# Attention and gated MLP on one core: the value turns spread over the tile, the second unit ahead of the mask, a free step between the value products

## The chip, the cores and the metric
The kernel runs on one core of a Trainium2 chip. The time is that of one execution on the device in microseconds (us); before the change the median of three runs is 2157.17 us (2156.26 to 2157.37). The profile is of one more execution, 2158.44 us. The engines are TensorE (PE), VectorE (DVE), ScalarE (ACT), GpSimd (POOL) and SyncE (SP), which issues the DMAs. Each takes its instructions in the order in which they were written, and waits at semaphores.

## The reference
```
x  = (4, 512, 1024) float32              # 2048 tokens
xn = layernorm(x)
q, k, v = xn @ Wq.T + bq, xn @ Wk.T + bk, xn @ Wv.T + bv     # 32 heads of 32, for each token
s  = einsum('bshd,bsgd->bshg', q, k) / sqrt(32)              # head against head, within a token
p  = softmax(where(s > 0.001, s, -inf))                      # over the last axis, 32 heads
a  = einsum('bshg,bsgd->bshd', p, v) @ Wo.T + bo
f  = (silu(xn @ Wg.T) * (xn @ Wu.T)) @ Wd.T   # int4 weights with a scale for each 128 inputs, 3584 wide
out = x + a + f
```
Attention is between the 32 heads of one token, so a tile of 128 tokens needs no other tile.

## The kernel before
Float32 values are split in a high and a low float16 part, and products are taken of the parts. The first part turns and splits Wq, Wk, Wv. Then the attention runs over 16 tiles of 128 tokens; the last of them shares its time with the output projection, and the MLP follows in tiles of 128 of its 3584 inner columns. The change touches the attention tiles alone.

In one round of the loop (`tile_2(i)` on each engine) there are 24 steps (`QUARTERS`). In each step TensorE does a quarter of a unit of the projection of tile i: `project(i, s)`, 6 matmuls of 512 columns. Four quarters are a unit (512 of the 3 x 1024 columns of q, k, v); six units are a tile. A unit goes from TensorE to VectorE (`unit_copy`, L992, with the bias), to ScalarE (`unit_part`, L768, high parts) and to GpSimd (`unit_part`, L1174, low parts), always listed at the fourth step of the unit (3, 7, 11 ...).

Behind the quarter a step does what the table STEPS (L228) lists for it. R0 to R3 are the turns of the queries of tile i, in blocks of eight transposes (L513), T4 to T7 the turns of the values of tile i - 1 (`batch`). They use two banks alternately, and the even blocks are copied out by ScalarE (`batch_copy`, L774), the odd ones by VectorE (L999). A block waits until the block before it in its bank was copied: L511, `wait_pos(pe, batch_out[m % 2], j * 4 + m // 2)`. So R0 of tile i waits for ScalarE's copies of all the even blocks of tile i - 1, T6 among them. R0 also waits for unit 1's low parts (L509). S0 to S3 are the scores of tile i - 1 (L529), copied out by ScalarE (L784); V0 to V3 the products of the probabilities and the values (L546), whose high parts ScalarE writes (L807) and whose low parts VectorE writes (L1028); V2 waits for V0's low parts and V3 for V1's. X is the split of the next tile's x (L756 on ScalarE, L975 on VectorE).

The line below STEPS says in which step the other work stands in each engine's list: the statistics and the norm of x, the shift by the row maximum (VectorE, L1006 and L1010), the exponentials (ScalarE, L790), the mask and the sum (VectorE, L1014 and L1017), the division (VectorE, L1021 and L1023), and the probabilities' split (P_AT: eight copies by ScalarE, L798, then eight differences by GpSimd, L1174), behind which SyncE transposes them by DMA (L1340). Within a step VectorE takes the unit's copy first, then the listed work of STEPS, then the softmax; ScalarE takes the listed work first, then the exponentials, the probabilities and the unit's parts. The order by which all of it is issued is that of these tables and nothing else.

Of the kernel before, what the change touches and what calls it, by code (L numbers as in the profile page):

```python
# [41 lines left out]
def build(nc, x_in, Wq, bq, Wk, bk, Wv, bv, Wo, bo, gate_q, gate_s, up_q, up_s, down_q, down_s, out):  # L42
# [26 lines left out]
    with ExitStack() as whole:  # L69
# [144 lines left out]
        def anchor(eng):  # L214
# [10 lines left out]

        STEPS = [["S0"], ["S1"], ["S2"], ["S3"], ["X", "T4"], ["T5"], ["T6"], ["T7"], [], [], [], [], ["R0"], ["R1"],  # L228
                 ["R2"], ["R3"], [], ["V0"], ["V1"], ["V2"], ["V3"], [], [], []]
        QUARTERS = len(STEPS)  # L230

        STATS_AT, ROOT_AT, NORM_AT, SHIFT_AT, EXP_AT, MASK_AT, DIVIDE_AT, P_AT = 0, 2, 2, 3, 4, 5, 6, 8

        LAST_UNITS = (QUARTERS - 2) // 2

# [29 lines left out]
        def steps_of(i, s):  # L265

            for name in STEPS[s]:
                kind, n = name[0], int(name[1:] or 0)
# [1233 lines left out]
```

How the kernel before makes its waits and increments, by code:

```python
        def wait_pos(eng, s, value):  # L292
            if not isinstance(value, int) or value > 0:
                eng.wait_ge(s, value)
# [175 lines left out]
        @block.tensor  # L471
        def _(pe):
            mm, turn = nc.tensor.matmul, nc.tensor.transpose
            pe.wait_ge(const_ready, 2)
            def weights(w):
                pe.wait_ge(w_loaded[w % 4], rows_landed(w))
                wait_pos(pe, w_hi, w - 2)
                wait_pos(pe, w_lo, w - 2)
                for k in range(KT):
                    last = turn(weight_pair(w)[:, k * P:(k + 1) * P], w_rows[:, w % 4, k * P:(k + 1) * P],
                                ident32[:])
                last.then_inc(w_turned, 1)
# [2 lines left out]
            def project(i, s):  # L488
                u, ks = s // 4, range(2 * (s % 4), 2 * (s % 4) + 2)
                if s == 0:
                    pe.wait_ge(x_turned, i * 16 + 16)
                if s % 4 == 0:
                    wait_pos(pe, unit_copied, i * 6 + (u - 1))
# [9 lines left out]
            def batch(j, m):  # L505
                mat = batch_matrix(m)
                if m % 4 == 0:
                    pe.wait_ge(unit_lo, j * 6 + (2 * mat + 2))
                wait_pos(pe, batch_out[m % 2], j * 4 + m // 2)
                for n in range(8):
                    last = turn(batch_bank(m)[:, n * P:(n + 1) * P], stacks[:, mat, 8 * (m % 4) + n, :], ident16[:])
                last.then_inc(batch_done, 1)
# [165 lines left out]
            pe.wait_ge(proj_out, 4 * KT)
            pe.wait_ge(ctx_lo, TT * 4)
```

## Time and profile before
| | us |
|---|---|
| median of three runs | 2157.17 |
| profiled execution | 2158.44 |
| its span, first to last instruction | 2156.5 |
| TensorE busy | 2034.0 |
| VectorE, ScalarE, GpSimd busy | 1581.5, 1253.2, 1348.5 |

The attention tiles lie between about 79 and 722 us, the last tile with the output projection up to about 800, the MLP behind it. Times in rows are from the start of the span. A row of the timeline has start, duration, engine, line and operation, then output <- input, shapes and count, and in brackets the engine's idle time before it with what ended it.

### The profile page before, as it was taken

Reading aid. Unit: us, or ns where it says so; the run is one execution under the profiler, and the core shown is the slowest. Engines: PE = TensorE matmul, PEld = TensorE weight load, DVE = VectorE, ACT = ScalarE, POOL = GpSimd, SP = SyncE. Lnnn points to the kernel's source line nnn. Section 1 sums busy time; section 2 is a strip of 40 time slices with the busy share of each in tenths; the row PEclk is TensorE's granted clock in tenths of the full one; section 3 lists DMA queues with packets and bytes.
Section 4 is the critical chain, followed back from the end, with each engine's and each line's share of the span. In section 5 each row is a group of like instructions: output and inputs, shape, how many; then the busy total and the mean of one; then the engine's idle time right before and its main releaser. Section 6 shows DMA issues by size and latency. Waiting matters only on the chain. (4 is left out here: it accounts for less than half of the span.)

```text
span 2156.5 us, 36938 instructions
## 1 busy us (share of the span) xinstructions
PE 2034.0 (94%) x10880; PEld 973.1 (45%) x10880; DVE 1581.5 (73%) x1584; ACT 1253.2 (58%) x2017; POOL 1348.5 (63%) x769
## 2 busy tenths in 40 slices
PE   8899899989999899989999999999999999999996
PEld 5454445544554444424444444444444444444444
DVE  5565656565656420099999999899989998999897
ACT  4577666766676531226566665666566656565653
POOL 1344454445444200018888888888888888888886
PEclk9999999999999999999999999999999999999998
DMA  8354345444533536211122122112211221122118
GB/s 289 86 118 94 88 93 118 90 88 94 120 88 69 147 93 235 59 44 50 49 66 55 49 58 62 51 49 68 59 44 49 68 58 44 49 68 58 44 25 317
DMA packets 330006, 185.97 MB, mean 86 GB/s; under 512 B 269168, under 2 KB 306032, under 8 KB 329968
## 3 DMA queue, kind: packets, MB, share of 16 engines
q1 hardware_dynamic: 329968, 185.46, 33.0%
q8 instruction: 24, 0.39, 0.1%
q14 instruction: 14, 0.11, 0.0%
HBM read 96.29 MB, written 25.17 MB: 56 GB/s over the span
## 5 line engine op out<-in xcount | busy, mean ns | idle before, releaser
L644 PE MATMUL banks<-xt,lower 128*128 128x512 f16 x3584 | 861.7, 379 | 29.9 <-ACT lower L895 16.2
L1212 POOL TENSOR_TENSOR acc<-acc,lower 128x1024 f32<-128x1024 f32 x327 | 772.0, 2366 | 175.2 <-ACT lower L922 175.2
L922 ACT ACTIVATE lower<-banks,down_scale 128x512 f32<-128x512 f32 x654 | 413.8, 683 | 355.2 <-PE banks L669 263.6
L1099 DVE SCALAR_TENSOR_TENSOR lower<-banks,gate_scale,lower 128x1024 f32<-128x1024 f32 x392 | 479.2, 1277 | 146.2 <-PE banks L644 140.3
L644 PEld LDWEIGHTS banks<-xt,lower 128*128 128x128 f16 x3584 | 337.4, 98 | 486.5 <-DVE lower L1099 80.2
L499 PE MATMUL banks<-wt,xt_tile 128*128 128x512 f16 x2304 | 548.5, 383 | 4.2 <-ACT wt L743 2.6
L1099 DVE SCALAR_TENSOR_TENSOR lower<-banks,up_scale,lower 128x1024 f32<-128x1024 f32 x392 | 479.5, 1278 | 51.0 <-PE banks L644 44.9
L1174 POOL TENSOR_TENSOR stacks<-unit,stacks 128x512 f16<-128x512 f32 x192 | 247.0, 1307 | 375.9 <-ACT stacks L768 375.9
L669 PE MATMUL banks<-lower 128*128 (+1 forms) x1792 | 458.6, 380 | 4.6 <-DMA lower<-lower 4.4
L499 PEld LDWEIGHTS banks<-wt,xt_tile 128*128 (+1 forms) x2304 | 216.7, 99 | 220.1 <-issue 9.9
L669 PEld LDWEIGHTS banks<-lower 128*128 (+1 forms) x1792 | 175.4, 98 | 216.9 <-issue 17.1
L1218 POOL TENSOR_TENSOR lower<-lower 128x1024 f32<-128x1024 f32 x54 | 127.5, 2361 | 191.0 <-DVE lower L1099 191.0
L768 ACT ACTIVATE stacks<-unit 128x512 f16<-128x512 f32 x192 | 110.1, 621 | 131.6 <-DVE unit L992 128.8
L586 PE MATMUL banks<-lower 128*128 128x512 f16 x768 | 170.5, 382 | 3.4 <-ACT acc L820 2.6
L1028 DVE TENSOR_TENSOR ctx_parts<-banks,ctx_parts 32x256 f16<-32x256 f32 x256 | 107.4, 420 | 83.8 <-ACT ctx_parts L807 80.7
L1121 DVE SCALAR_TENSOR_TENSOR acc<-banks,down_scale,acc 128x1024 f32<-128x1024 f32 x106 | 135.6, 1279 | 22.3 <-PE banks L669 22.3
L999 DVE COPY turned<-banks 128x1024 f16<-128x1024 f16 x64 | 77.9, 1217 | 64.4 <-PE banks L513 64.4
L513 PE MATMUL banks<-ident,stacks 128*128 128x128 f16 x1024 | 80.3, 223 | 45.4 <-ACT turned L774 27.7
L807 ACT ACTIVATE ctx_parts<-banks 32x256 f16<-32x256 f32 x256 | 96.0, 375 | 45.1 <-PE banks L546 40.9
L1222 POOL TENSOR_TENSOR lower<-lower 128x1024 f32 (+1 forms) x54 | 115.5, 2139 | 2.1 <-ACT lower L909 2.1
L586 PEld LDWEIGHTS banks<-lower 128*128 128x128 f16 x768 | 74.8, 98 | 92.8 <-issue 6.5
L513 PEld LDWEIGHTS banks<-ident,stacks 128*128 128x128 f16 x1024 | 66.3, 100 | 86.9 <-ACT turned L774 34.8
(57 smaller groups left out, 1331.4 us busy)
## 6 DMA issues: line engine op xcount, KB each, us to landing
lower<-in_L_ffn_gate_q_dram SPq DMA_DIRECT2D x28, 512.0 KB, 3.6
lower<-in_L_ffn_up_q_dram SPq DMA_DIRECT2D x28, 512.0 KB, 4.4
lower<-in_L_ffn_down_q_dram SPq DMA_DIRECT2D x28, 512.0 KB, 3.9
x_tile<-in_L_attn_x_dram SPq DMA_DIRECT2D x16, 512.0 KB, 3.6
xt_scratch<-xt_tile SPq DMA_DIRECT2D x16, 512.0 KB, 2.8
ctx_scratch<-ctx_parts SPq DMA_DIRECT2D x64, 128.0 KB, 2.1
lower<-ctx_scratch SPq DMA_DIRECT2D x4, 2048.0 KB, 9.3
xt<-xt_scratch SPq DMA_DIRECT2D x4, 2048.0 KB, 15.6
```

The lines of the kernel that those rows point to most:

```text
L499: last = mm(psum[:, u % 2, :], xt_tile[:, :, :].rearrange("p a b -> p (a b)")[:, bass.ds(at, P)], wt[:, u // 2, wp, k, (u % 2) * BANK:(u % ...
L513: last = turn(batch_bank(m)[:, n * P:(n + 1) * P], stacks[:, mat, 8 * (m % 4) + n, :], ident16[:])
L586: last = mm(psum[:, output_bank(n), :], wo_t[:, wp, k, ho * P:(ho + 1) * P], ctx_t[c % 2][:, :, cp, k, :], start=(k == 0 and m == 0), stop ...
L644: last = mm(psum[:, 2 * (slot % 3) + c, :], gu_t[:, mat, g, :], xt[:, (2 * half + c) * CT:(2 * half + c + 1) * CT, part, g, :], start=(par ...
L669: last = mm(psum[:, bank, :], weights[:, bass.ds((t % 2) * (KT * P) + ho * P, P)], h_flat[:, bass.ds(at, BANK)], start=(part == HI), stop= ...
L922: run(down_tmp[:, buffer, c * BANK:(c + 1) * BANK], psum[:, 6 + c, :], ACT.Copy, scale=scale)\
L1099: v.scalar_tensor_tensor(out=acc_of[:, half, :], in0=gu_pair(slot % 3), scalar=scale[:, :, :].rearrange("p t k -> p (t k)")[:, bass.ds(t * ...
L1121: v.scalar_tensor_tensor(out=acc[:, half, ho, :], in0=gu_pair(slot % 3), scalar=down_scale[:, :, :].rearrange("p h t -> p (h t)")[:, bass. ...
L1174: return g.tensor_tensor(dst, src, hi, ALU.subtract)
L1212: g.tensor_tensor(acc[:, half, ho, :], acc[:, half, ho, :], down_tmp[:, buffer, :], ALU.add).then_inc(down_added, 1)
L1218: g.tensor_tensor(h_sb[:, half, :], h_sb[:, half, :], u_acc[:, half, :], ALU.mult).then_inc(h_done, 1)
L1222: g.tensor_tensor(h_part(t, half, LO), h_sb[:, half, :], h_part(t, half, HI), ALU.subtract)\
```

## The change
The four value turns T4 to T7 stood in steps 4 to 7 and now stand in 5, 6, 9 and 10. The exponentials go from step 4 to 5, the mask from step 5 to 7, where it stands behind the second unit's copy in VectorE's list, and the division from 6 to 7. The probabilities stay in step 8. V0 and V1 go one step ahead, and step 18 is free between V1 and V2.
```diff
-        STEPS = [["S0"], ["S1"], ["S2"], ["S3"], ["X", "T4"], ["T5"], ["T6"], ["T7"], [], [], [], [], ["R0"], ["R1"],
-                 ["R2"], ["R3"], [], ["V0"], ["V1"], ["V2"], ["V3"], [], [], []]
+        STEPS = [["S0"], ["S1"], ["S2"], ["S3"], ["X"], ["T4"], ["T5"], [], [], ["T6"], ["T7"], [], ["R0"], ["R1"],
+                 ["R2"], ["R3"], ["V0"], ["V1"], [], ["V2"], ["V3"], [], [], []]
         QUARTERS = len(STEPS)
 
-        STATS_AT, ROOT_AT, NORM_AT, SHIFT_AT, EXP_AT, MASK_AT, DIVIDE_AT, P_AT = 0, 2, 2, 3, 4, 5, 6, 8
+        STATS_AT, ROOT_AT, NORM_AT, SHIFT_AT, EXP_AT, MASK_AT, DIVIDE_AT, P_AT = 0, 2, 2, 3, 5, 7, 7, 8
```

## Rows read from the trace of the kernel before

**Rows 1.** The page's first part: busy us, share of the span, instructions.
```profile
PE 2034.0 (94%) x10880; PEld 973.1 (45%) x10880; DVE 1581.5 (73%) x1584; ACT 1253.2 (58%) x2017; POOL 1348.5 (63%) x769
```
**Rows 2.** Waits, 130 to 690 us: waiting engine and line <- awaited: us in total, times, longest.
```profile
PE banks L513 <- ACT turned L774: 25.6, 13, 2.0
...
PE banks L513 <- POOL stacks L1174: 11.1, 13, 1.2
...
PE banks L546 <- DVE ctx_parts L1028: 5.6, 13, 0.4
...
PE banks L513 <- DVE turned L999: 3.9, 8, 0.5
```
**Rows 3.** Timeline, TensorE in one tile: T4, T5, T6, quarters, R0, V1, V2, next S0.
```profile
300.20 0.61 PE L513 MATMUL banks<-ident,stacks 128*128 128x128 f16 x8
...
301.94 0.61 PE L513 MATMUL banks<-ident,stacks 128*128 128x128 f16 x8
...
305.81 0.62 PE L513 MATMUL banks<-ident,stacks 128*128 128x128 f16 x8 [1.97 <-ACT turned L774]
...
308.66 6.64 PE L499 MATMUL banks<-wt,xt_tile 128*128 128x512 f16 x30
...
316.55 0.62 PE L513 MATMUL banks<-ident,stacks 128*128 128x128 f16 x8 [1.24 <-POOL stacks L1174]
...
326.56 0.61 PE L546 MATMUL banks<-probs_t,turned 128*128 128x128 f16 x8
...
328.89 0.62 PE L546 MATMUL banks<-probs_t,turned 128*128 128x128 f16 x8 [0.43 <-DVE ctx_parts L1028]
...
336.28 0.61 PE L529 MATMUL banks<-turned 128*128 128x128 f16 x8
```
**Rows 4.** The other engines in that tile, and line L975 in all tiles (ns min/median/max).
```profile
304.73 1.02 ACT L774 ACTIVATE turned<-banks 128x1024 f16<-128x1024 f16 x1
...
306.94 1.21 DVE L999 COPY turned<-banks 128x1024 f16<-128x1024 f16 x1
...
308.16 1.22 DVE L1014 SCALAR_TENSOR_TENSOR p_c<-s_c,p_c 128x1024 f32<-128x1024 f32 x1
...
311.06 1.22 DVE L1023 TENSOR_TENSOR p_c<-p_c,sums 128x1024 f32<-128x1024 f32 x1
312.20 0.68 DVE L992 SCALAR_TENSOR_TENSOR unit<-banks,bias_qkv 128x512 f32<-128x512 f32 x1
...
313.97 2.54 ACT L798 ACTIVATE p_stack<-p_c 128x256 f16<-128x256 f32 x8
...
314.14 2.27 POOL L1174 TENSOR_TENSOR stacks<-unit,stacks 128x512 f16<-128x512 f32 x2 [6.11 <-ACT stacks L768]
...
L975 DVE TENSOR_TENSOR x_parts<-x_tile,x_parts x16: 1225/2176/2176, 8.3 to 649.4; 128x1024 f16<-128x1024 f32 x16
```
**Rows 5.** Timeline, ScalarE from V2 to the next copies of the scores.
```profile
329.55 1.53 ACT L807 ACTIVATE ctx_parts<-banks 32x256 f16<-32x256 f32 x4 [0.81 <-PE banks L546]
...
331.35 1.15 ACT L768 ACTIVATE stacks<-unit 128x512 f16<-128x512 f32 x2 [0.26 <-DVE unit L992]
...
337.74 4.66 ACT L784 ACTIVATE s_c<-banks 32x256 f32<-32x256 f32 x12
```
**Rows 6.** Timeline, TensorE behind its two long stands, in the weights' part and near the end.
```profile
58.45 2.10 PE L499 MATMUL banks<-wt,xt_tile 128*128 128x512 f16 x6 [2.56 <-ACT wt L743]
...
2106.32 1.16 PE L669 MATMUL banks<-lower 128*128 128x512 f16 x4 [4.41 <-DMA lower<-lower]
```
**Rows 7.** Slices of 2 us: busy us of PE, PEld, DVE, ACT, POOL; granted clock; DMA share; GB/s.
```profile
350.00:352.00 2.00, 2.00 (x7) 0.64 (x5) 1.99 (x3) 1.99 (x3) 1.10 (x1) 0.50 0.07 16
...
2106.00:2108.00 2.00, 1.68 (x6) 0.71 (x7) 1.94 (x3) 1.66 (x2) 0.00 (x0) 0.78 0.76 221
2108.00:2110.00 2.00, 2.00 (x6) 0.76 (x5) 1.13 (x1) 1.37 (x2) 0.00 (x0) 0.50 1.02 373
2110.00:2112.00 2.00, 2.00 (x10) 0.83 (x8) 1.19 (x1) 0.68 (x2) 1.93 (x1) 0.87 1.02 403
```

## The prediction
> **What bounds the kernel now.** I read the page first: TensorE is busy for 94% of the span [rows 1], and the change touches only the attention tiles, so the question is what holds TensorE inside one of them. The list of waits for the stretch of twelve and a half tiles (130 to 690 us) names all of it: turns of the values that wait for a ScalarE copy, turns of the queries that wait for a GpSimd part, value products that wait for VectorE, turns that wait for VectorE's copy [rows 2]. A tile repeats every 43.07 us (scores of head block 0 at 293.22 and, 43.06 later, at 336.28; 101.30 to 661.08 for the first query turn holds 13 such periods). In the timeline of one tile [rows 3] the reader can place the waits. A block of eight turns plus one quarter of the projection takes 1.74 us when nothing waits (T4 at 300.20, T5 at 301.94); a quarter alone is 6 of the 30 matmuls in 6.5 us, 1.30. T6 comes 3.87 after T5, so 2.13 late; T7 (0.45 ahead of the thirty matmuls at 308.66) is 0.66 late; from T7 to R0 it is 8.34 where 0.45 + 5 x 1.30 = 6.95 would do, 1.39 late; V2 comes 2.33 after V1, 0.59 late. Together 4.77 us a tile.
>
> But TensorE is not what sets the 43.07. With 4.77 us of slack it is pulled along by a chain that closes on itself through the other engines, and that is what I follow:
> (a) The copies of the scores out start at 294.68 (one period before 337.74, [rows 5]) and lead over the norm of x, the shift and the exponentials to the mask at 308.16, the division at 311.06, the second unit's copy at 312.20, its GpSimd part at 314.14, whose end at 316.41 releases R0 at 316.55 [rows 3, 4]. That is 21.87 us.
> (b) From R0 TensorE goes through R1 to R3, V0, V1 to V2 at 328.89; V2's high parts on ScalarE at 329.55, a gap of 0.27, unit 4's parts at 331.35, V3's high and low parts, unit 5's copy and parts, and the next scores out at 337.74 [rows 5]: 8.85 after V2.
>
> **The change, part by part.** No instruction is added or removed; their order in each engine's queue changes. I keep the anchor 294.68 and the durations of the rows.
>
> T4 and T5 one step later, T6 and T7 three: T4 needs no new wait. T5's turns would be done near 304.3; VectorE only comes to its copy at 306.94 anyway, behind the low part of x. T6 now comes at 307.9, after T4's copy, which ScalarE ended at 305.75; T7 at 309.6, after T5's copy, which ended at 308.15 [rows 4]. Both waits (2.13 and 0.66) go. By themselves they gain nothing, since the chain (a) does not go through them.
>
> The second unit ahead of the mask: its copy (0.69) goes at 308.07, right behind T5's copy, the mask to 308.68 instead of 308.16, so the division would start 0.52 late, at 311.58. Unit 1's high parts run on ScalarE at 308.80 to 309.95, its GpSimd part at 310.02 to 312.29 where it now has 314.14 to 316.41. So what holds R0 today is 4.1 us earlier: the edit does what it says.
>
> It has a price on VectorE. GpSimd's part now runs beside the division. The trace shows what that does: the low part of x took 1.23 in the one tile without a GpSimd operation beside it and 2.18 in the median [rows 4]. So the division, ready at 311.58, ends about 1.17 after 312.29, at 313.47, where unhindered it would end at 312.80. The bounds are 0 and 0.95 for that hold; I take 0.67. The Trainium skill, page "SBUF — State Buffer", section "Who interferes with whom", has the rule that a VectorE instruction with two inputs in SBUF and a GpSimd one that reads SBUF exclude each other, and the one that issued second waits for all of the other; by that rule the division waits, and the mask, which ends at 309.90, just escapes. The trace agrees (2.18 against 1.23).
>
> **Where the gain is lost.** T6 moves from step 6 to step 9, but the copies of the probabilities (P_AT) stay at step 8. T6's copy is ScalarE's, so it moves in ScalarE's queue from ahead of the eight probability copies to behind them, and these wait for the division. T6's turns are done by 308.5, but ScalarE stands at the probabilities until 313.5, copies them (2.54, the next operation starts 2.45 behind their start [rows 4]), and copies T6 at 315.97 to 316.98. R0 writes the bank that T6's copy reads and waits for it: R0 at 317.04, 0.49 later than now. TensorE, with its two early waits gone, arrives for R0 much sooner. By the loop below S0 comes 1.20 ahead of the scores out, so at 293.49, and twelve quarters of 1.30 and eight blocks of 0.44 behind it is 312.6. It stands there for 4.4 us in one piece, where it stood 2.13, 0.66 and 1.39.
>
> V0 and V1 one step earlier and a free step before V2: V2 stays at its place, 11.77 behind R0 if nothing waits; it was 12.34. V0 is 6.98 behind R0, its high parts 0.72 later and 1.55 long, its low parts 1.72: done 10.97 behind R0, 0.8 before V2 asks. The 0.59 goes, and as VectorE is through V1 sooner, so does the gap of 0.27 before unit 4's parts: V2 to scores out 8.58. Nothing is late next; V3 has 0.8 in hand too, and the next S0 follows V3 by 0.44 + 4 x 1.30 = 5.64, that is 19.15 behind R0. The probabilities' transposes start 2.3 earlier than now, so V0 does not wait for them.
>
> The sum of the loop without the clock: R0 22.36 behind the anchor (21.87 + 0.49), then 11.77 + 8.58: 42.71, against 43.07. That is -0.36 in each of 14 periods, +0.64 in the first tile and -0.86 from the last R0 to the end: -5.3 us.
>
> **The clock.** A stand of 4.4 us is long. Two stands of over 2.2 us, 2.56 at 58.45 and 4.41 at 2106.32 [rows 6], were both followed by half clock (1.2 instead of 2.4 GHz): the slices from 2106 on grant 0.78, 0.50, 0.87 [rows 7], that is 0.44 + 1.00 + 0.26 = 1.70 us of full clock lost, and the same three figures stand from 58 on. (The only other stands so long are in the loading of the first weights, and the clock fell there too.) Five of the 13 stands of 2.13 before T6 were followed by the same (the one at 348.88 by 0.81, 0.50, 0.83). Today these five cost nothing: they fall where TensorE has slack before R0 (in the tile of 348.88 R0 came 43.07 behind the one of 316.55 all the same). After the change the stand ends at R0, and from R0 to V2 TensorE is itself the chain. Bounds per tile: 1.70 above; below, if the clock falls half-way through the stand, 2.2 us of the low stretch (1.70 / 0.5 = 3.4 long) are spent standing, and 0.6 is lost. I take 1.5, nearest to the two long stands, which lost all 1.70. With 15 tiles: +22.5, bounds +9 and +25.5.
>
> The last tile (its steps run beside the output projection from 722 to 790): the four softmax operations stand in one block of 4.1 us in step 7, where they were spread over three steps, and the waits of T6 and T7 go. I see gains and losses of 1 to 2 us and take 0, bounds -2 and +2. All behind it is unchanged.
>
> Sum on the profiled execution (2156.5 of span, 2158.4 in all): 2158.4 - 5.3 + 22.5 = 2175.6. The median of the runs shown is 1.3 lower: 2174.
>
> **Rivals.**
> The clock costs nothing. For it: eight of 13 stands of 2.13 cost no clock. Against it: both stands of over 2.5 did. Time 2157.2 - 5.3 = 2152. It becomes "no change" once a tile loses 0.36 on the average.
> The division is not held and the mask neither: R0 0.67 earlier, the loop 42.04, the stand 3.7. The loop is then 1.03 shorter than now; a clock loss of 0.6 to 1.5 a tile makes 15 x (-0.43 to +0.47), 2151 to 2164; it is no gain from 1.0 lost a tile on.
> The change releases R0: if T6's copy did not bind (ScalarE gets the probabilities early enough), R0 would go at TensorE's arrival, some 4 us earlier, 15 x (3.9 + 0.6) = 67 us less waiting, 2090. Against it is the order of the queue: the copy is issued behind an instruction that waits for a division that cannot end before 312.8. It would need T6 in step 8 or less.
> The hold is dearer and the clock stays up: 0.95 instead of 0.67, and the mask held too by about 0.5: loop 43.5, +6, 2163.
>
> **Chances.** Forecast 0.68 (2165 to 2181), clock rival 0.12, division not held 0.08, R0 released 0.03, hold alone 0.09. A measurement of this kernel tells 0.2%, 4.3 us, from no change. Faster: the release, half of the clock rival and a third of the second, 0.12. Same: the other half, and another part of the second, 0.11. Slower: what is left, 0.77. The range takes in the partial clock losses and leaves the released case and most of the clock rival out: 2157 to 2181.
>
> **What would show it.** A wait of 4.4 us of TensorE before R0 in every tile, released by ScalarE's copy of T6, and no waits before T6 and T7. ScalarE's order: probabilities, then the copy. The division at 1.9 instead of 1.22, the mask at 1.22. No wait of V2. Granted clock in the attention tiles well below the 0.98 of now, near 0.96, with a low stretch behind each R0. A period of 44.2 between tiles. It is wrong if R0 goes without that wait, if the clock is as before, or if VectorE's low parts bind again.

## The result and the profile after
The changed kernel takes 2176.15 us (median of 4 runs, 2173.83 to 2179.71) against 2157.27 us (2156.26 to 2159.0): a ratio of 1.0088, 95% interval 1.0071 to 1.0106. It is slower by 0.9%, 2 us above the forecast of 2174. The profiled execution, the shortest of the four, took 2173.83 us with a span of 2171.9, 15.4 more than before.

The page's first part of the changed kernel shows nothing of it: the engines are as busy as in [rows 1].
```profile
PE 2037.7 (94%) x10880; PEld 981.2 (45%) x10880; DVE 1588.5 (73%) x1584; ACT 1255.5 (58%) x2017; POOL 1348.9 (62%) x769
```
The waits from 130 to 690 us do. Where [rows 2] had four kinds, TensorE now has one, released by ScalarE, 4.3 us long and 13 times; and ScalarE's probability copies wait for the division (L1023).
```profile
PE banks L513 <- ACT turned L774: 55.5, 13, 4.3
...
ACT p_stack L798 <- DVE p_c L1023: 46.1, 13, 3.5
```
The timeline of one tile answers to [rows 3, 4]: S3, T4, T5, T6, the second unit's copy, the mask, T7, GpSimd's part, the division, the probabilities, T6's copy, R0, R1, V2, the next S0 and the next scores out (start, duration, engine, line, operation).
```profile
302.02 0.61 PE L529 MATMUL banks<-turned 128*128 128x128 f16 x8
...
305.06 0.61 PE L513 MATMUL banks<-ident,stacks 128*128 128x128 f16 x8
...
306.80 0.61 PE L513 MATMUL banks<-ident,stacks 128*128 128x128 f16 x8
...
311.13 0.61 PE L513 MATMUL banks<-ident,stacks 128*128 128x128 f16 x8
...
311.41 0.67 DVE L992 SCALAR_TENSOR_TENSOR unit<-banks,bias_qkv 128x512 f32<-128x512 f32 x1
...
312.01 1.21 DVE L1014 SCALAR_TENSOR_TENSOR p_c<-s_c,p_c 128x1024 f32<-128x1024 f32 x1
...
312.87 0.61 PE L513 MATMUL banks<-ident,stacks 128*128 128x128 f16 x8
...
313.35 2.27 POOL L1174 TENSOR_TENSOR stacks<-unit,stacks 128x512 f16<-128x512 f32 x2 [1.98 <-ACT stacks L768]
...
314.89 1.80 DVE L1023 TENSOR_TENSOR p_c<-p_c,sums 128x1024 f32<-128x1024 f32 x1
...
316.81 2.56 ACT L798 ACTIVATE p_stack<-p_c 128x256 f16<-128x256 f32 x8 [3.54 <-DVE p_c L1023]
...
319.28 1.00 ACT L774 ACTIVATE turned<-banks 128x1024 f16<-128x1024 f16 x1
...
320.33 0.98 PE L513 MATMUL banks<-ident,stacks 128*128 128x128 f16 x8 [4.26 <-ACT turned L774]
...
323.67 0.70 PE L513 MATMUL banks<-ident,stacks 128*128 128x128 f16 x8
...
333.76 0.61 PE L546 MATMUL banks<-probs_t,turned 128*128 128x128 f16 x8
...
341.13 0.61 PE L529 MATMUL banks<-turned 128*128 128x128 f16 x8
...
342.37 4.66 ACT L784 ACTIVATE s_c<-banks 32x256 f32<-32x256 f32 x12
```
T6 and T7 no longer wait, and V2 has no wait either. GpSimd's part is done at 315.62, but R0 goes at 320.33, when ScalarE has copied T6, which it does behind the probabilities. R1 comes 3.34 behind R0 where 1.74 would do: the clock. The slices of 2 us (TensorE's busy time and instructions first, the granted clock third from the end) show it, as [rows 7] did:
```profile
318.00:320.00 2.00, 0.00 (x0) 0.00 (x0) 0.43 (x1) 2.00 (x6) 2.00 (x4) 1.00 0.00 0
320.00:322.00 2.00, 1.67 (x11) 1.12 (x12) 0.00 (x0) 1.89 (x4) 2.00 (x4) 0.61 0.84 162
322.00:324.00 2.00, 2.00 (x10) 0.90 (x9) 0.00 (x0) 0.46 (x1) 2.00 (x4) 0.54 1.03 192
324.00:326.00 2.00, 2.00 (x22) 1.29 (x20) 1.23 (x1) 0.00 (x0) 0.90 (x1) 1.00 1.01 209
```
That is 0.78 + 0.92 = 1.70 us of full clock lost behind this R0, and the like stands behind each of the 13 R0 from 143.04 to 675.12. The 12 periods between them take 532.08 us, 44.34 each. One period has no low stretch (time at half clock) at its start, the first:
```profile
100.38 0.61 PE L513 MATMUL banks<-ident,stacks 128*128 128x128 f16 x8 [2.77 <-ACT turned L774]
143.04 1.03 PE L513 MATMUL banks<-ident,stacks 128*128 128x128 f16 x8 [4.27 <-ACT turned L774]
```
42.66 us. So the loop itself is shorter than the 43.07 of before, and the clock adds 1.68.

### The profile page after: what moved, and what is told of

The parts are those of the page before. It is cut to its first block and busy times, and to the rows that moved or that the text cites. A ratio compares the mean times of both kernels' runs of the same rounds, so it can differ in the third digit from the quotient of the medians.

```text
span 2171.9 us, 36938 instructions
## 1 busy us (share of the span) xinstructions
PE 2037.7 (94%) x10880; PEld 981.2 (45%) x10880; DVE 1588.5 (73%) x1584; ACT 1255.5 (58%) x2017; POOL 1348.9 (62%) x769
## 5 line engine op out<-in xcount | busy, mean ns | idle before, releaser
L499 PE MATMUL banks<-wt,xt_tile 128*128 128x512 f16 x2304 | 557.8, 388 | 4.2 <-ACT wt L743 2.6
L586 PE MATMUL banks<-lower 128*128 128x512 f16 x768 | 170.8, 382 | 3.8 <-ACT acc L820 2.6
L1174 POOL TENSOR_TENSOR p_stack<-p_c,p_stack 128x256 f16<-128x256 f32 x128 | 81.0, 670 | 61.0 <-ACT p_stack L798 61.0
L586 PEld LDWEIGHTS banks<-lower 128*128 128x128 f16 x768 | 74.9, 98 | 93.7 <-issue 7.1
## 6 DMA issues: line engine op xcount, KB each, us to landing
xt<-xt_scratch SPq DMA_DIRECT2D x4, 2048.0 KB, 15.5
```

The costliest lines, as they stand in the source:

```text
L499: last = mm(psum[:, u % 2, :], xt_tile[:, :, :].rearrange("p a b -> p (a b)")[:, bass.ds(at, P)], wt[:, u // 2, wp, k, (u % 2) * BANK:(u % ...
L586: last = mm(psum[:, output_bank(n), :], wo_t[:, wp, k, ho * P:(ho + 1) * P], ctx_t[c % 2][:, :, cp, k, :], start=(k == 0 and m == 0), stop ...
L1174: return g.tensor_tensor(dst, src, hi, ALU.subtract)
```

## The experiments
All were timed beside the kernel before on the same chip; ratios are to it, with 95% intervals. Line numbers in rows of kernels with added lines are a few higher than the listing's.

**Is it the clock?** Ahead of R0, in its stand, TensorE does 18 matmuls that nobody uses.
```diff
                     for kind, n in steps_of(i, s):
+                        if kind == "R" and n == 0:
+                            pe.wait_ge(s_out, i * 4)
+                            for _ in range(18):
+                                mm(psum[:, 4, :], <a part of xt_tile>, wt[:, 0, HI, 0, 0:BANK], start=True, stop=True)
```


> The changed kernel with 18 extra matmuls of 512 columns (3.9 us at the full clock) that TensorE does ahead of each query turn R0, into a bank that nobody reads; the results are the same. They fill the stand of 4.3 us and release nothing. Theory (the stand costs by the half clock behind it, 1.7 us of work in each tile on the chain R0 to V2): the period falls from 44.34 to about 42.7, no low stretch behind R0, 2153 to 2158 us, 18 to 23 below the changed kernel. Rival (the clock is a bystander; the tile is long because of the order of the copies or the held division alone): the period stays at 44.3 or grows, 2176 us or more.


Measured: 2159.22 us (2157.28 to 2160.72, 10 runs), 1.0005 (0.9996 to 1.0015). The only edit adds 3.9 us of useless work to each tile, and the kernel is 17 us faster than without it. The timeline shows the filling (L605) and what is left of the stand:
```profile
353.27 4.05 PE L605 MATMUL banks<-wt,xt_tile 128*128 128x512 f16 x18
...
357.80 0.61 PE L513 MATMUL banks<-ident,stacks 128*128 128x128 f16 x8 [0.48 <-ACT turned L778]
...
359.53 0.61 PE L513 MATMUL banks<-ident,stacks 128*128 128x128 f16 x8
```
R1 follows R0 by 1.73 again, the period is 42.76 (315.04 to 357.80), and no slice between 90 and 720 us grants under 0.97. The rival falls. The time is 1 us above the band, though the period is as foreseen. The filling is longer than the stand in two of its 15 tiles: the changed kernel stood 2.77 before its first R0 and 1.63 before its last, and there R0 now comes 0.95 and 2.1 us later (25.44 from the first tile's turns at 75.83 to R0 at 101.27, where it was 24.49; 42.12 between the last two R0, where it was 41.72 with 1.7 of it the clock's). These 3 us are the price of the filling and not of the order. The runs of before were 1.2 higher in this comparison, too.

**Is it T6's copy behind the probabilities?** They go to step 9, where ScalarE's list has T6's copy first.
```diff
-        ... SHIFT_AT, EXP_AT, MASK_AT, DIVIDE_AT, P_AT = ... 3, 5, 7, 7, 8
+        ... SHIFT_AT, EXP_AT, MASK_AT, DIVIDE_AT, P_AT = ... 3, 5, 7, 7, 9
```


> The changed kernel with the probabilities' copies and differences (P_AT) in step 9, behind T6's copy in ScalarE's list, instead of step 8. Theory (R0 waits for T6's copy only because that copy stands behind the probabilities): R0 goes at TensorE's arrival, some 4 us earlier; the copy of R0 is now the one behind the probabilities, so R2 waits about 2 us; loop 40.4 to 41, 2120 to 2130 us. Rival (the division that GpSimd holds and the late mask are what costs, wherever the copy stands): at most 1 us a tile is gained, 2160 us or more.


Measured: 2118.22 us (2117.72 to 2120.32), 0.9817 (0.98 to 0.9833). One digit turns 0.9% slower into 1.8% faster. R0 no longer waits for ScalarE; R2 does, for R0's copy, as foreseen, and the period is 40.24:
```profile
302.37 0.62 PE L513 MATMUL banks<-ident,stacks 128*128 128x128 f16 x8 [1.57 <-ACT turned L774]
342.61 0.62 PE L513 MATMUL banks<-ident,stacks 128*128 128x128 f16 x8 [1.57 <-ACT turned L774]
```
R2's wait is 1.57 where about 2 was said, so the period is a little under the 40.4 to 41 of the expectation and the time 2 us below its band.

**The free step between the value products alone**, in the kernel before.
```diff
-                 ["R2"], ["R3"], [], ["V0"], ["V1"], ["V2"], ["V3"], [], [], []]
+                 ["R2"], ["R3"], ["V0"], ["V1"], [], ["V2"], ["V3"], [], [], []]
```


> The kernel before with V0 and V1 one step earlier and the free step between V1 and V2, nothing else of the change. Theory (the loop runs through R0, V2 and the next scores out): V2's wait of 0.59 and the gap of 0.27 go, 0.84 a tile, 2144 to 2148 us, the better figure if the half clock behind T6's stand stays free. Rival (TensorE or another chain sets the period, and V2's wait is slack like that of T6): 2157 us.


Measured: 2147.01 us (2145.02 to 2148.74), 0.9945 (0.9928 to 0.9961). R0 still waits for GpSimd as in [rows 3], V2 for nothing, and the period is 42.23 (271.62 to 313.85) where 43.07 - 0.84 was foreseen. The loop through the other engines is confirmed: a wait of 0.59 and the gap of 0.27 behind it, both on the loop, give 0.84.

**The value turns alone**, in the kernel before (T4 to T7 in steps 5, 6, 9, 10).
```diff
-        STEPS = [["S0"], ["S1"], ["S2"], ["S3"], ["X", "T4"], ["T5"], ["T6"], ["T7"], [], [], [], [], ["R0"], ["R1"],
+        STEPS = [["S0"], ["S1"], ["S2"], ["S3"], ["X"], ["T4"], ["T5"], [], [], ["T6"], ["T7"], [], ["R0"], ["R1"],
```


> The kernel before with only the value turns moved, T4 to T7 in steps 5, 6, 9, 10. Theory: T6's copy again stands behind the probabilities on ScalarE, and T5's copy now comes between mask and division on VectorE: the division ends near 313.5 instead of 312.3, R0 comes about 2 us late behind a stand near 4 us, with the half clock behind it: +3 to +4 us a tile, 2200 to 2215 us. Rival (the moved turns are harmless and the loss came from the mask behind the second unit's copy): 2157 us or less.


Measured: 2209.88 us (2209.71 to 2211.32), 1.0239 (1.0222 to 1.0256). The stand before R0 is 3.07 and behind it the matmuls run at half clock; the 13 periods from 103.04 to 709.29 take 46.63 each, between 46.0 and 47.6.
```profile
103.04 0.61 PE L513 MATMUL banks<-ident,stacks 128*128 128x128 f16 x8 [3.16 <-ACT turned L774]
...
241.79 1.03 PE L513 MATMUL banks<-ident,stacks 128*128 128x128 f16 x8 [3.07 <-ACT turned L774]
...
289.40 1.03 PE L513 MATMUL banks<-ident,stacks 128*128 128x128 f16 x8 [3.07 <-ACT turned L774]
...
709.29 1.03 PE L513 MATMUL banks<-ident,stacks 128*128 128x128 f16 x8 [3.07 <-ACT turned L774]
```
The period of 47.61 from 241.79 begins with a low stretch of twice the usual length: the slices from 240 to 248 grant 0.73, 0.50, 0.50 and 0.56, 3.4 us of full clock lost instead of 1.7. T6 still waits here, 0.44 for T4's copy, and T7 waits 1.46 for T5's copy, which VectorE does behind the mask; the mask takes 2.00 (at 230.69) beside a GpSimd part, where it took 1.22. The moved turns are the harmful part of the change, worth +51 us by themselves. The other two parts bring it back to +19.

**The softmax line alone**, in the kernel before.
```diff
-        STATS_AT, ROOT_AT, NORM_AT, SHIFT_AT, EXP_AT, MASK_AT, DIVIDE_AT, P_AT = 0, 2, 2, 3, 4, 5, 6, 8
+        STATS_AT, ROOT_AT, NORM_AT, SHIFT_AT, EXP_AT, MASK_AT, DIVIDE_AT, P_AT = 0, 2, 2, 3, 5, 7, 7, 8
```


> The kernel before with only the softmax line of the change (exponentials in 5, mask and division in 7, behind the second unit's copy); turns and products as before. Theory: unit 1's low parts come before TensorE's arrival, so R0's wait of 1.4 goes, but the division ends 2 to 3 us later (T7's copy and GpSimd's hold ahead of the mask), the probabilities with it, and R0's copy behind them makes R2 wait: within 1 us a tile of the kernel before, 2145 to 2165 us. Rival (the second unit's place by itself is worth all of R0's wait, 1.4 a tile): 2137 us.


Measured: 2156.98 us (2154.99 to 2159.59, 10 runs), 0.9995 (0.9985 to 1.0004). R0's wait is gone and R2's (0.32) has come, and T6's and V2's stay: the time of the rival, 2137, is not reached.
```profile
303.56 0.62 PE L513 MATMUL banks<-ident,stacks 128*128 128x128 f16 x8 [1.95 <-ACT turned L774]
...
316.86 0.62 PE L513 MATMUL banks<-ident,stacks 128*128 128x128 f16 x8 [0.32 <-ACT turned L774]
...
360.01 0.62 PE L513 MATMUL banks<-ident,stacks 128*128 128x128 f16 x8 [0.32 <-ACT turned L774]
...
402.14 0.62 PE L513 MATMUL banks<-ident,stacks 128*128 128x128 f16 x8 [0.32 <-ACT turned L774]
```
The time hides that the loop became shorter. From 360.01 to 402.14 it is 42.13, 0.94 less than before, which is R0's wait of 1.25 less R2's of 0.32. From 316.86 to 360.01 it is 43.15, for behind T6's stand at 345.69 the clock falls (346 to 348 at 0.50), and with R0's wait gone 1.0 of that lands on the loop. The last tile has more half clock than before as well (718 to 726 and 752 to 756).

**The same edit, once T6's copy is out of the way.** From the kernel with the probabilities in step 9, mask and division go back ahead of the second unit's copy.
```diff
-        ... EXP_AT, MASK_AT, DIVIDE_AT, P_AT = ... 5, 7, 7, 9
+        ... EXP_AT, MASK_AT, DIVIDE_AT, P_AT = ... 5, 6, 6, 9
```


> The kernel of the experiment with the probabilities in step 9, with mask and division in step 6, ahead of the second unit's copy, as in the kernel before. It asks what that edit is worth once T6's copy is out of the way. Theory: the division ends 1.2 earlier and unhindered, 1.22 instead of 1.80, but unit 1's parts come 4 us later and push T6's copy and then the probabilities on ScalarE: R0 about 2 and R2 about 1.8 later, period near 42, 2140 to 2147 us. Rival (GpSimd's hold on the division is what matters): the period falls below 40.2, under 2118 us.


Measured: 2168.2 us (2167.11 to 2168.81), 1.0043 (1.0026 to 1.006): a miss by 20 us, of the rival by more. The bare period was right: 42.22 from 361.40 to 403.62. But nine of the twelve periods from 143.60 to 665.30 are 43.89 long, and these begin with a low stretch. I had left out a wait: the quarter of step 12 writes the bank of unit 1 (L495), so it waits 1.5 for the unit's copy, and R0 2.1 more behind it, and behind the two stands the clock falls again.
```profile
317.50 0.62 PE L513 MATMUL banks<-ident,stacks 128*128 128x128 f16 x8 [2.13 <-POOL stacks L1174]
317.96 2.09 PE L499 MATMUL banks<-wt,xt_tile 128*128 128x512 f16 x6
...
357.79 1.47 PE L499 MATMUL banks<-wt,xt_tile 128*128 128x512 f16 x6 [1.50 <-DVE unit L992]
361.40 0.62 PE L513 MATMUL banks<-ident,stacks 128*128 128x128 f16 x8 [2.13 <-POOL stacks L1174]
...
361.85 1.46 PE L499 MATMUL banks<-wt,xt_tile 128*128 128x512 f16 x6
```
The six matmuls behind R0 took 2.09 in one tile and 1.46 in the next; 43.89 - 42.22 = 1.67 is the price of one low stretch, within one execution. The placing of the second unit, worth nothing in the time of the kernel before, is worth 50 us here (2168.2 to 2118.2): 1.98 in each of 14 periods (42.22 to 40.24), some 28 us, and nine low stretches of 1.67, 15 us; the rest lies ahead of these periods and behind them.

**What holds R2?** With the probabilities in step 9, unit 2's high parts go behind R0's copy in ScalarE's list.
```diff
-                    if s % 4 == 3 and projects(i):
+                    if s % 4 == 3 and s != 11 and projects(i):
                         unit_part(i, s // 4)
+                    if s == 12 and projects(i):
+                        unit_part(i, 2)
```


> The kernel with the probabilities in step 9, and unit 2's high parts on ScalarE behind R0's copy (step 12) instead of ahead of it. Theory (R2's wait of 2.0 is the copy of R0 behind probabilities and unit 2's parts): R2's wait falls by about 1.0, period 39.2, 2102 to 2106 us. Rival (the period is now held elsewhere): 2118 us.


Measured: 2105.79 us (2104.72 to 2106.66), 0.9755 (0.9739 to 0.9771), period 39.20 (298.65 to 337.85), R2's wait 0.53 instead of 1.57.

**And the last two quarters of the probabilities behind R0's copy too.**
```diff
                     if s == P_AT:
-                        for q in range(4):
+                        for q in range(2):
                             prob_hi(i - 1, q)
+                    if s == 12:
+                        for q in range(2, 4):
+                            prob_hi(i - 1, q)
```


> As the one with unit 2's parts behind R0's copy, and the last two quarters of the probabilities' copies behind R0's copy too. Theory: no wait of TensorE is left in a tile, the period is TensorE's own 24 x 1.30 + 16 x 0.44 = 38.3, 2088 to 2094 us, clock 1.00 in the tiles. Rival (a chain through the other engines closes before that): a period of 38.8 or more with a new wait, 2098 us or more.


Measured: 2095.85 us (2093.0 to 2096.64), 0.9706 (0.9689 to 0.9722), the best version: 2.9% under the kernel before. TensorE's waits for ScalarE are gone from the tiles, a period is 38.50 (R1 of two tiles):
```profile
292.69 0.62 PE L513 MATMUL banks<-ident,stacks 128*128 128x128 f16 x8
...
331.19 0.62 PE L513 MATMUL banks<-ident,stacks 128*128 128x128 f16 x8
```
0.2 more than TensorE's own 38.3, since R1 comes 0.24 late behind T7's copy by VectorE. The time is 2 us above the band; the last tile now begins with a low stretch of 10 us (658 to 669, 5 us of full clock lost), which I had not foreseen.

**The held division.** The changed kernel with 15 filling matmuls, and GpSimd's part of unit 1 made to wait until the division is done.
```diff
             def unit_part(i, u):
+                if u == 1 and not (isinstance(i, int) and i == 0):
+                    pool.wait_ge(norm_done, i)
                 pool.wait_ge(unit_hi, i * 6 + (u + 1))
```


> The changed kernel with 15 filling matmuls ahead of R0 (clock kept up, 3.2 us, ending before R0's release) and, in GpSimd's list, a wait for the division ahead of unit 1's low parts, so that the two do not run side by side; the results are the same. Theory (GpSimd's part holds the division for 0.6 and this is passed on to R0): division 1.22 instead of 1.80, the probabilities, T6's copy and R0 0.58 earlier, period 42.2 against 42.76 with the filling matmuls alone; unit 1's parts end near 2.3 behind the division, before R0. 2149 to 2152 us. Rival (R0 is released by something that does not come from the division, or GpSimd's part now comes too late): 2159 us or more.


Measured: 2149.32 us (2147.88 to 2151.99), 0.9961 (0.9947 to 0.9975). The group of divisions now takes 1225 ns each, where the changed kernel had a median of 1803:
```profile
L1027 DVE TENSOR_TENSOR p_c<-p_c,sums 128x1024 f32<-128x1024 f32 x16 | 19.6, 1225 | 0.5
```
```profile
L1023 DVE TENSOR_TENSOR p_c<-p_c,sums x16: 1227/1803/1807, 94.9 to 768.6; 128x1024 f32<-128x1024 f32 x16
```
(the first of the experiment, mean ns; the second of the changed kernel, ns min/median/max). The period is 42.18 (270.00 to 312.18), 0.58 less than with the 18 filling matmuls alone: all of the hold was passed on to R0.

**Did the half clock cost the kernel before anything?** Nine filling matmuls ahead of T6, in its stand.
```diff
+                        if kind == "T" and n == 6 and projects(i):
+                            pe.wait_ge(s_out, (i - 1) * 4 + 3)
+                            for _ in range(9):
+                                mm(psum[:, 4, :], <a part of xt_tile>, wt[:, 0, HI, 0, 0:BANK], start=True, stop=True)
```


> The kernel before with 9 filling matmuls (1.95 us) ahead of T6 in its stand of 2.13. It asks whether the half clock behind five of the 13 stands costs the kernel before anything. Theory (it falls into the slack ahead of R0): no low stretch in the tiles, the period stays 43.07, 2156 to 2160 us. Rival (the five cost part of their 1.7 each): 2150 to 2154 us.


Measured: 2160.59 us (2156.47 to 2162.94, 11 runs), 1.0007 (0.9998 to 1.0016). The tiles up to 720 us have no low stretch any more and R0 comes every 43.07 us as ever (273.27 to 316.33), so the five low stretches did cost nothing. The time is 0.6 us above the band; in the traced execution the last tile runs at half clock from 724 to 734, longer than before (728 to 732).

## Why the prediction was right
By its own steps:

The loop. R0 was foreseen 22.36 behind the scores out and came 22.32 behind them (298.01, one period before 342.37, to 320.33). The period without the clock was put at 42.71; it is 42.66 in the one free period and 42.76 with the filling. The moved value products gave 0.84 alone, and the place of the second unit freed R0 of GpSimd, both as argued. That T6's and T7's waits were worth nothing by themselves was not tested alone, since in the fourth experiment T6's only fell to 0.44 and T7's grew to 1.46; but the sum above leaves them out and comes to the measured period.

Where the gain is lost. T6's copy behind the probabilities: the wait is 4.26 where 4.4 was said, and moving the probabilities by one step removes it. This is shown by the second experiment. The fourth and the fifth show where it comes from: with the moved turns alone R0 waits 3.07 for that copy, with the softmax line alone it does not wait at all.

The held division. 1.80, where 0.67 over 1.22 makes 1.89; the mask is 1.21 and just escapes, as said. Its 0.58 is on the chain. The rule of the Trainium skill, page "SBUF — State Buffer", section "Who interferes with whom", is that of a VectorE instruction with two inputs in SBUF and a GpSimd one that reads SBUF the later waits for the earlier. Both rows agree with it.

The clock. I took 1.5 a tile and 15 tiles, 22.5. It is 1.68 and 13 tiles, 21.8: the first R0 of the profiled execution stood 2.77 and the last before the output projection 1.63, and behind these no slice was under 0.97. The term came out right by luck, by two errors that offset each other. The reading under it, that every stand of over 2.5 had cost clock, was too strong: here the stands of 2.55 (at 58.59) and 2.77 cost none, and in the trace of before the slices behind the very first stand, 5.41 long, grant 1.00.

The rest. -5.3 + 21.8 is 16.5; the span grew by 15.4. Before the attention tiles the execution after was 1.5 ahead of the one before, since the low stretch at 58 [rows 6, 7] was not there: the first turn stood at 75.89 instead of 77.43. What is left for the order of the instructions is 15.4 + 1.5 - 21.8 = -4.9, where -5.3 was said. From the last R0 to the first projection matmul (L586) it is 26.25 where it was 26.13: the -0.86 of the sum did not come, while the periods gave a little more than 0.36 each. Behind that the last tile, taken as 0, is 0: the first such matmul comes 15.5 later, the last 15.4. The other three executions took 2175.73 to 2179.71 us, at a mean clock of 0.981 to 0.984 against 0.985 of the traced one; they have no trace, so where they lost it is not shown.

What I had not valued is the other side: the edit that released R0 of GpSimd was already enough, together with the moved value products (0.5% alone), for a gain of 1.8%, had the probabilities moved one step too. I gave the release 67 us; it gave 40 against the kernel before, because R2 then waited for R0's copy behind the same probabilities; the eighth experiment, without that wait, gives 63.

## What to carry to other kernels
In a schedule of lists, moving one step's work moves each engine's share of it past whatever stands between in that engine's own list: look for a long wait there (here eight copies that wait for a division) before looking at the engine that is moved for. Shorten waits that lie on the loop that sets the period; merging harmless short stands into one long one can cost more than their sum, because the clock behind it is paid by work that is on the chain. A digit in the order table was worth 2.7%, so try the neighbouring places of the instruction that now ends the longest wait.

## What the runs showed of the hardware
A useless matmul can save time: 270 of them (18 in each of 15 tiles) made the changed kernel 17 us faster by keeping the granted clock at 2.4 GHz.

The price of one fall to 1.2 GHz was the same in three ways: 1.70 by the slices, 1.68 between periods of the changed kernel, 1.67 between those of the sixth experiment. Some low stretches were twice as long and cost 3.4 by the slices (the fourth experiment), and some of the usual length cost nothing or 1.0 (the kernel before and the fifth experiment, where TensorE had slack behind them).

In the changed kernel the low stretch began within about 0.3 us of R0 in all 13 tiles (2 us slices: 142 to 144 at 0.73 with R0 at 143.04, 674 to 676 at 0.85 with R0 at 675.12), so that it fell on work alone and cost its full 1.7. From the first of them to the last it only moved from 0.1 ahead of R0 to 0.3 behind it. In the kernel before it followed only five of 13 stands of 2.13. Why it kept step with R0 so closely is left open.
